# Gate products of the first row tile moved behind the up tiles, and gate loads and row copies moved with them

**Profiler page.** How to read it: one execution, slowest core, us unless ns; L and a number is a source line. 1 busy time by engine, 2 the same in 40 slices (tenths; PEclk the granted TensorE clock), 3 DMA queues, 4 the chain that set the end, 5 groups by cost and what they waited for, 6 DMA issues and landing times.

```text
span 304.4 us, 4266 instructions; the slowest of 8 cores (295.4 to 304.4 us)
## 1 busy us (share of the span) xinstructions
PE 287.5 (94%) x1541; PEld 246.7 (81%) x1541; DVE 192.7 (63%) x346; ACT 173.6 (57%) x285; POOL 207.3 (68%) x111
## 2 busy tenths in 40 slices
PE   7799999999999999999998799999999799998990
PEld 7799999988988987788886588888888588887980
DVE  4375637863848958876535330466855999996366
ACT  3564796476777789987335271565566724437200
POOL 0294086689868899965948314788998699899500
PEclk9999999999999999999999989999999989999997
DMA  6995045432222213342189994255556376654003
GB/s 151 288 351 177 3 139 138 145 133 68 59 83 71 74 64 121 102 142 66 58 294 283 320 320 164 78 200 176 179 200 205 104 235 216 207 189 158 0 3 135
DMA packets 14516, 46.41 MB, mean 152 GB/s; under 512 B 1824, under 2 KB 3104, under 8 KB 14496
## 3 DMA queue, kind: packets, MB, share of 16 engines
q1 hardware_dynamic: 14208, 46.14, 47.3%
q10 hardware_dynamic: 288, 0.00, 0.0%
HBM read 45.09 MB, written 1.05 MB: 152 GB/s over the span
## 4 chain that ended last, share of the span: by engine, by line
PE 65%; DVE 16%; DMA 7%; POOL 5%; ACT 3%; issue 2%; SPq 0%; DVEq 0%; ACTq 0%
PE bank L1125 12%; DVE products L1085 10%; PE bank L1119 8%; PE bank L1121 8%; PE bank L1120 8%; PE bank L1126 6%; DMA w_st<-in_w_up 5%; PE bank L1257 3%; PE bank L1248 3%; DMA c_st<-in_ctxT 2%; PE bank L1158 2%; PE bank L1349 2%; PE bank L1363 2%; PE bank L1351 2%; PE bank L1350 2%
## 5 line engine op out<-in xcount | busy, mean ns | idle before, releaser
L755 POOL TENSOR_TENSOR w_lo<-w_st,w_hi 128x1024 fp32r<-128x1024 f32 x55 | 133.8, 2447 | 54.0 <-ACT w_hi L559 54.0
L559 ACT ACTIVATE w_hi<-w_st 128x1024 fp32r<-128x1024 f32 x56 | 58.3, 1052 | 24.6 <-PE bank L1121 21.2
L1125 PE MATMUL bank<-x_parts,w_hi 128*128 128x512 f32 x128 | 45.3, 399 | 0.0
L1126 PE MATMUL bank<-x_parts,w_lo 128*128 128x256 f32 x128 | 36.0, 281 | 0.0
L1085 DVE CUSTOM_DVE_ANT_0 products<-bank,gate_bc 128x512 f32<-128x512 f32 x32 | 34.2, 1185 | 0.7 <-ACT bank L559 0.7
L755 POOL TENSOR_TENSOR p_lo<-t,p_hi 128x512 fp32r<-128x512 f32 x24 | 30.7, 1296 | 4.3 <-ACT p_hi L693 4.2
L1125 PEld LDWEIGHTS bank<-x_parts,w_hi 128*128 128x128 f32 x128 | 24.1, 188 | 6.0
L1119 PE MATMUL bank<-w_hi,h_hi 128*128 128x512 f32 x64 | 25.9, 404 | 1.9 <-POOL w_lo L755 1.9
L1119 PE MATMUL bank<-x_parts,w_hi 128*128 128x256 f32 x96 | 27.5, 286 | 0.0
L1120 PE MATMUL bank<-x_parts,w_hi 128*128 128x256 f32 x96 | 27.2, 283 | 0.0
L1121 PE MATMUL bank<-x_parts,w_lo 128*128 128x256 f32 x96 | 27.1, 283 | 0.0
(11 more groups left out here) (184 smaller groups left out, 720.4 us busy)
## 6 DMA issues: line engine op xcount, KB each, us to landing
w_st<-in_w_down SPq DMA_DIRECT2D x20, 512.0 KB, 3.4
w_st<-in_w_up SPq DMA_DIRECT2D x16, 512.0 KB, 3.3
w_st<-in_w_q SPq DMA_DIRECT2D x12, 512.0 KB, 3.7
w_st<-in_w_o SPq DMA_DIRECT2D x12, 512.0 KB, 3.3
gate_bc<-in_w_gate SPq DMA_DIRECT2D x8, 512.0 KB, 12.0
w_st<-in_w_fc SPq DMA_DIRECT2D x4, 512.0 KB, 8.7
kv_st<-in_w_kv SPq DMA_DIRECT2D x4, 384.0 KB, 10.5
w_st<-in_w_kv SPq DMA_DIRECT2D x3, 384.0 KB, 9.1
```

The lines of the kernel that those rows point to most:

```text
L559: copy = lambda o, i_: nc.scalar.activation(o, i_, ACT.Copy)
L755: return nc.gpsimd.tensor_tensor(out_, x32, hi.bitcast(F32), ALU.subtract)
L1125: mm(bank_.rearrange("p (a s) -> p a s", a=2), w, parts, start=first, stop=False)
L1126: return mm(bank_[:, 0:SEQ], wl, parts[:, 0, :], start=False, stop=final)
```

**Timings so far.**

| what | value |
|---|---|
| time, median of 3 runs | 304.06 us |
| the profiled execution | 306.22 us, span 304.4 us on core 6 |
| spans of the cores | 295.4 to 304.4 us |
| PE busy | 287.5 us, 94% |
| DVE, ACT, POOL busy | 192.7, 173.6, 207.3 us |
| up tiles on TensorE | first product at 186.1 us, first down product at 231.3 us: 2.83 us a tile |
| gate products on VectorE | 32, from 235.1 to 268.0 us (first and last start) |
| first up unit's load | issued 155.94 us; ScalarE's split of it starts at 170.95 us |

**Task.**

```python
x = x + jnp.tanh(g_xattn[0]) * attention(_layernorm(x), ctx_4096, Wq, Wk, Wv, Wo)
hidden = _layernorm(x)
logits = jnp.einsum('bsh,he->bse', hidden, gate_w)              # 1024 -> 8
routing_weights, selected_experts = jax.lax.top_k(logits, 2)
h = jax.nn.relu(jnp.einsum('bsh,hi->bsi', hidden, up_w)) ** 2   # 1024 -> 2048
shared_out = jnp.einsum('bsi,ih->bsh', h, down_w)               # 2048 -> 1024
x_latent = jnp.einsum('bsh,hl->bsl', hidden, fc1_w)             # 1024 -> 512
expert_out = jnp.einsum('bsl,lm->bsm', x_latent, expert_w)
moe_out = expert_out * jnp.sum(routing_weights, axis=-1, keepdims=True)
routed_out = jnp.einsum('bsl,lh->bsh', moe_out, fc2_w)
x = x + jnp.tanh(g_ffn[0]) * _layernorm_gamma_beta(shared_out + routed_out)
```

**Modification.** Eight gate products of the first half of the first row tile are issued one by one behind `up` tiles 5 to 12 on VectorE; their row copy stands behind `up` tile 4 on ScalarE, into bank 2. The other three row copies stand behind `down` 0 (one) and `down` 1 (two). Gate loads 0 to 3 are issued behind the last output unit, ahead of all fc1 units, once the last attention product is done; loads 4 to 7 go behind up units 8, 10, 12 and 14. The semaphore of the gate loads is one for each half.

```diff
+GATE_UP = 5
+GATE_LOADS = {U_FC1 - 1: (0, 1, 2, 3), U_UP + 8: (4,), U_UP + 10: (5,), U_UP + 12: (6,), U_UP + 14: (7,)}
...
-    s += [("up", j) for j in range(UT)] + [("xnP", tt, h) for tt in range(TT) for h in range(2)]
-    s += [("down", c) for c in range(LAT_AT)] + [("latT", tt) for tt in range(TT)]
+    s += [("up", j) for j in range(GATE_UP)] + [("xnP", 0, 0)] + [("up", j) for j in range(GATE_UP, UT)]
+    s += [("down", 0), ("xnP", 0, 1), ("down", 1), ("xnP", 1, 0), ("xnP", 1, 1)]
+    s += [("down", c) for c in range(2, LAT_AT)] + [("latT", tt) for tt in range(TT)]
...
-             "ln2T": (0, 1, 6, 7), "fc1": (5, 4), "xnP": (7, 0, 1, 6), "latT": (7, 0), "exp": (1, 6, 7, 0),
+             "ln2T": (0, 1, 6, 7), "fc1": (5, 4), "xnP": (2, 7, 0, 1), "latT": (7, 0), "exp": (1, 6, 7, 0),
...
                 load_unit(u)
-                if U_FC1 <= u < U_FC1 + GATE_PARTS:
-
-                    if u == U_FC1:
-                        when_full(sp, ("pv", SLOTS - 1))
-                        sp.wait_ge(o_ready, KV - 1)
-                    part = slice((u - U_FC1) * P // GATE_PARTS, (u - U_FC1 + 1) * P // GATE_PARTS)
+                if u == U_FC1 - 1:
+                    when_full(sp, ("pv", SLOTS - 1))
+                elif u == U_UP + 8:
+                    sp.wait_ge(o_ready, KV - 1)
+                for n in GATE_LOADS.get(u, ()):
+                    part = slice(n * P // GATE_PARTS, (n + 1) * P // GATE_PARTS)
                     sp.dma_start(gate_bc[:, part].rearrange("q p k e -> q (p k e)"),
-                                 w_gate[part].rearrange("p k e -> (p k e)").partition_broadcast(P)).then_inc(gate_loaded, 16)
+                                 w_gate[part].rearrange("p k e -> (p k e)").partition_broadcast(P)).then_inc(gate_loaded[2 * n // GATE_PARTS], 16)
...
+            def gate_product(job, e):
+
+                tt, h = job[1:]
+                b = when_full(dve, job)
+                gate_of = gate_bc[:, h * P // 2:(h + 1) * P // 2].rearrange("q p k e -> q (p k) e")
+                tile, each = tt * 2 + h, EXPERTS - 1
+                if e == 0 and tt == 0:
+                    dve.wait_ge(gate_loaded[h], 8 * GATE_PARTS)
+                if e == 1 and tile:
+                    when_read(dve, ("xnP", (tile - 1) // 2, (tile - 1) % 2))
+                elif e != 1 and tile + e:
+                    dve.wait_ge(gate_product_done, tile * each + max(e - 1, 0))
+                op = v_.tensor_tensor_reduce(products[:, e % 2, :], bank[b][:, :], gate_of[:, :, e], 1.0, 0.0,
+                                             ALU.mult, ALU.add, logit_parts[:, h, tt, e:e + 1])
+                op.then_inc(gate_product_done if e < each else read[b], 1)
...
+                    if GATE_UP <= s[1] < GATE_UP + EXPERTS:
+                        gate_product(("xnP", 0, 0), s[1] - GATE_UP)
                     if s[1] == UT - 1:
                         split_up(s)
                 elif kind == "xnP":
 
                     tt, h = s[1:]
...
+                    if tt + h:
+                        for e in range(EXPERTS):
+                            gate_product(s, e)
```

More of the change, by code:

```diff
@@ L389, in layer_kernel @@
         x_loaded = [sem(f"x_loaded{t}") for t in range(TT)]
-        g_loaded, tanh_ready, gate_loaded = (sem(n) for n in ("g_loaded", "tanh_ready", "gate_loaded"))
+        g_loaded, tanh_ready = sem("g_loaded"), sem("tanh_ready")
+        gate_loaded = [sem(f"gate_loaded{h}") for h in range(2)]
         ident_zeroed, ident_ready, ones_ready, key_ones_ready = (
@@ L400, in layer_kernel @@
         o_hi_done, o_ready = sem("o_hi_done"), sem("o_ready")
-        gate_product, lat_scaled, lat_hi_done, moe_hi_done = (
-            sem(n) for n in ("gate_product", "lat_scaled", "lat_hi_done", "moe_hi_done"))
+        gate_product_done, lat_scaled, lat_hi_done, moe_hi_done = (
+            sem(n) for n in ("gate_product_done", "lat_scaled", "lat_hi_done", "moe_hi_done"))
         sum_done, relu_done, square_done, h_hi_done = (
```

**Estimate beforehand.** The prediction took TensorE to bound the kernel, idle only for short waits between output projection and last down product. Its terms, -1.9 - 0.8 - 3.2 - 1 + 1.5 = -5.4 us, gave 298.7 us, range 296.0 to 302.3.

**Effect.** New time over old: 0.9916, so faster.

The changed kernel takes 302.10 us (median of 12 runs, 300.75 to 303.58) against 304.74 us for the kernel before on the same chip: ratio 0.9916, 95% interval 0.989 to 0.9942. It is faster by 2.6 us where 5.4 us were forecast. The profiled executions took 306.22 us before and 302.65 us after. In a few runs the cores of one die show a lower granted clock and take longer, up to 331 us in all: the medians and ranges here include them, the ratios, their intervals and the mean spans leave them out.

A forecast was written before the change was run, and what follows sets the result against it.

The forecast's parts named there:

- the term for the output stage: Output stage up to the first up product: fewer gate loads beside fc1 and first up loads save 3.2 us, 2.2 plus about 1 of clock.
- The 1 us of clock: Output stage: about 1 us comes back from the lower granted clock, 0.87 in 165 to 178 us on the core read.
- three waits: TensorE's waits: 2.2 us before fc1 behind x_parts, 1.9 us early in down behind w_lo, 0.8 us before latent transposes behind lat_rows.
- its way to a slower kernel: Rival: VectorE's lag in up tiles starves TensorE, clock falls, gate loads delay fc1's first split; about 306 us; chance of slower 0.04.
- The down stage: Down products: waits of 1.9 us (w_lo) and 0.8 us (lat_rows) go, and about 1 us of clock returns; -3.7 us.
- about 1 us for the clock: Down products: 0.04 of 11 us in 232 to 243 us, and as much again behind it, returns with the 1.9 us wait.
- The up tiles: Up tiles: VectorE overruns in tiles 6, 8 and 10, about 2.5 us; some 1 us of slack leaves 1.5 us of new waits.
- the 2.75 us of the prediction: Up tiles: VectorE's time for a tile with a gate product, 0.69 + 0.43 + 0.41 + 1.13 + 0.09, beside 2.83 us of TensorE.

**Why the prediction missed: the output stage gave nothing.**

The direction was right, the size was not: 5.4 us were forecast and 2.6 us measured (304.74 to 302.10 us, ratio 0.9916 with a 95% interval of 0.989 to 0.9942). The main cause of the measured gain is the down stage, 4.4 us shorter because two waits of TensorE are gone, and on six of the eight cores the lower clock that came with them; the up tiles gave back 2.2 us of it. The main cause of the miss is the term for the output stage: 3.2 us forecast, 0.2 us found.

**The output stage (forecast -3.2 us, measured -0.2 us; this step failed).** The argument was that fewer gate loads beside the first weights let the split of the first up unit come sooner, and with it the `x_parts` copy that TensorE waited 2.2 us for. That wait did go, but the split came only 0.3 us sooner on average (166.6 against 167.0 us), and three things were overlooked.

- The 2.2 us were read from one core. Of the others only two had such a wait (0.5 and 1.1 us); the mean over the eight is 0.5 us. The 1 us of clock was read there too: the granted clock of 0.87 in this stage stood on two cores before and on two after.
- The prediction listed three waits. The trace of its own core had a fourth, 1.3 us one step earlier, for the normalised rows `xn`. It was the more usual one, 1.1 us on average over the cores, and nothing in the change was set against it.
- The four gate loads were put ahead of the fc1 units. A unit then needs 13.0 us from issue to landing on the slowest core, and the first one is split at 160.66 us; four splits follow in a row on ScalarE and hold back the inverse deviation until 165.35 us, 3 us after its input is ready. The mean wait for `xn` was 1.5 us after the change (0.9 and 1.3 us in two other kernels with the same order of loads), so the two waits together stayed at 1.6 and 1.5 us. With the four gate loads issued behind the fc1 units, which are then also issued sooner, a unit landed in 3.6 us and the mean wait for `xn` fell to 0.5 us. The stage went from 56.6 to 55.2 us (of which up to 0.9 us is what one execution differs from another), and the kernel took 300.23 us (ratio 0.981). With all gate loads in their old places it took 302.90 us and the stage again 56.6 us.

The prediction had named this delay, but only as a part of its way to a slower kernel, and judged against the first use of the fc1 weights on TensorE. No core waited for them there. They were late for ScalarE, where something else stood behind them. The Trainium skill (DMA: Bandwidth & Descriptors, section "Two DMAs through the same engine are not ordered") says that descriptors in one queue of a DMA engine start in order. The traces agree: over the cores a unit takes 3.3 to 4.4 us with the gate loads behind it, 6.0 to 9.0 us with one between each two (the kernel before) and 10.7 to 13.0 us with all four ahead.

**The down stage (forecast -3.7 us, measured -4.4 us; right in mechanism, a little small).** The row copies in one block on ScalarE delayed the next weight splits, and the 32 products in one block delayed the routing weights. The block on core 6 of the kernel before (start, length):

```profile
233.80 4.24 ACT L559 ACTIVATE bank<-xn 128x512 f32<-128x512 f32 x4
237.99 3.89 ACT L559 ACTIVATE w_hi<-w_st 128x1024 fp32r<-128x1024 f32 x4
```

Both waits (1.9 and 0.8 us) are gone. The rest is clock and restart: before, six of the eight cores took 48.6 or 48.7 us for this stretch and two took 47.0 and 47.1 us; after, all take 43.7 or 43.8 us. I had taken about 1 us for the clock from one core, where it was 0.96 in 232 to 243 us; in that stretch two of the others had 1.00, one 0.86 and four 0.84. Even on its own core the term was short: 0.96 over 232 to 275 us is 1.7 us.

**The two parts of the change need each other (not said in the prediction, which added them up).** With the copies spread, but all 32 products left behind the last up tile, TensorE came to the latent transposes sooner and waited 3.5 us for the scaled latent rows; the down stretch was 49.0 us (48.2 us before the change) and the kernel took 304.50 us (ratio 0.9942, with a mean span no shorter than before). So the copies alone are worth nothing in this stretch: they turn one wait into another. The early products without the spread copies were not tried.

**The up tiles (forecast +1.5 us, measured +2.2 us; right in mechanism).** VectorE's tile with a product is shorter than TensorE's 2.83 us (2.6 us from sum to sum; the 2.75 us of the prediction adds up records that overlap a little), and only the tiles that also hold an addition of 1.56 us (4.2 us) or the scaling of beta run over. The lag goes through ScalarE's in-order weight split and GpSimd to TensorE. With the two additions moved to tiles 13 and 14 the up stage took 45.3 us with all eight products in it. The size was off in the sum: the prediction's own terms give an excess of 3.3 us (0.7 us in tile 6 and 1.4 us in each tile with an addition, less 0.1 us in each tile between), and it wrote 2.5 us. Measured are 2.9 us, of which 2.2 us reached TensorE, so 0.7 us was absorbed and not 1 us. One thing that uses up slack, and that the sum had left out, is GpSimd's split: beside each addition it took 3.14 us instead of 2.40 us (in the kernel before, two splits beside an addition took 5.35 us instead of 4.80 us, and nothing stopped). How much of the missing slack this is was not measured by itself. The Trainium skill (SBUF — State Buffer, section "Who interferes with whom") says that a VectorE instruction with two SBUF inputs contends with a GpSimd instruction that reads SBUF, and one with a single SBUF input does not. The trace agrees with both: the addition reads two SBUF tensors, and the gate product, one of whose inputs is in PSUM, left the split at 2.40 us.

**What the total hid.** The time lies in the predicted range only by luck, 0.2 us inside its end, and of three errors two cancelled: the output stage gave 3.0 us less than forecast, the down stage 0.7 us more and the up tiles cost 0.7 us more. In the last stretch 0.3 us were lost, and that was not followed up.

**What to carry to other kernels.**

When a load is moved ahead of others in one queue, look not only at the product that uses the delayed data but at the in-order engine that touches them first, and at what stands behind that step in its list: here the rows' normalisation, not the fc1 product, was the victim. Work that fits a tile on average (2.6 of 2.83 us) still stops the consumer when it lands in the tiles that hold something else; put it where the idle time is, tile by tile. With eight cores on shared memory, read a wait from all cores before it is a term of the sum: 2.2 us on the slowest core was 0.5 us on average, and another core was the slowest after.

**What the runs showed of the hardware.**

A short wait of TensorE costs more than itself, and how much differs between cores. Core 5 before and core 5 after, busy time by stretch (PEclk is the third number from the right):

```profile
234.00:237.00 3.00, 2.80 (x13) 1.99 (x11) 3.00 (x7) 3.00 (x5) 0.81 (x1) 1.00 0.57 194
237.00:240.00 3.00, 1.28 (x3) 1.08 (x4) 3.00 (x7) 1.95 (x3) 3.00 (x2) 0.80 0.00 1
240.00:243.00 3.00, 3.00 (x10) 2.33 (x9) 3.00 (x7) 0.00 (x0) 3.00 (x2) 0.63 0.68 187
```

```profile
237.00:240.00 3.00, 3.00 (x15) 2.48 (x14) 3.00 (x7) 2.55 (x4) 3.00 (x2) 1.00 0.69 214
240.00:243.00 3.00, 3.00 (x15) 2.46 (x14) 3.00 (x5) 1.66 (x2) 3.00 (x3) 1.00 0.82 216
```

One idle time of 1.9 us is followed by a granted clock of 0.63 over the next 3 us, a mixture of the full level (2.4 GHz) and the half level (1.2 GHz), and 10 products are done there instead of 15. Cores 0 and 4 had the same wait and kept 1.00 over 232 to 243 us; their down stretch was 1.5 us shorter. The kernel with spread copies and all products behind the up tiles shows the same spread between cores: after one wait of 3.5 us on each, the down stretch took from 47.5 us (core 4, granted clock 1.00 over 243 to 275 us) to 50.1 us (core 3, 0.89). The four stops of up to 0.4 us in the up tiles left the clock at 1.00 on every core, although TensorE lost 2.2 us in that stage. What decides between the cores stays open.
